# Graph layer with experts: source one-hots in batches of 16 edge chunks, in 64 by 50, with the degree matmuls in a ring behind them

## What was changed

Each source is split into its low 6 bits (64 values) and the rest (50 values). For 16 chunks at a time, VectorE makes both one-hots with one compare each, against a row of numbers, from source values that are stored in pairs. The one-hots go to a ring of 4 batches; TensorE runs the 16 degree matmuls of a batch when it is there, into a 64 by 50 sum, and gives the slot back. Batches 0 to 3, 4 to 6, 7 to 11 and 12 to 25 stand before, between and behind the weight-range, window-start and round-number chains, on both engines. ScalarE takes the root of the sum in two instructions, one for each half of the partitions, and no longer waits for the degree scale before it copies turned rows. VectorE normalises the first five tiles before it waits for the root.

```diff
+    DL = 64
+    DH = 2 * NT
+    DB = 16
+    DR = 4
...
-        lowh = early(P, [NCH], F16)
-        highh = early(P, [NCH], F16)
-        highhot = early(P, [NT, NCH], F16)
+        srclow = early(P, [NCH, 2], F16)
+        srchigh = early(P, [NCH, 2], F16)
+        srclows = early(P, [DR * DB, DL], F16).rearrange("p (r c) l -> p r c l", r=DR)
+        srchighs = early(P, [DR * DB, DH], F16).rearrange("p (r c) l -> p r c l", r=DR)
...
+        DCUT = (4, 7, 12)
...
             act.wait_ge(s_deg, 1)
-            act.activation(deg[:], bank[7][:, 0:NT], ACT.Sqrt, bias=1.0).then_inc(s_sqrt, 1)
+            halves = bank[7][0:DL, 0:DH].rearrange("p (t h) -> p t h", h=2)
+            for h in range(2):
+                act.activation(deg[h * DL:(h + 1) * DL, :], halves[:, :, h], ACT.Sqrt, bias=1.0).then_inc(s_sqrt, 1)
...
-            act.wait_ge(s_rs, 1)
             feature_loop(act, copy_rows, copy_features)
...
-            dve.tensor_scalar(lowI[:], srcI[:], P - 1, None, ALU.bitwise_and)
-            link(dve.tensor_scalar(highI[:], srcI[:], 7, None, ALU.arith_shift_right))
-            dve.tensor_copy(lowh[:], lowI[:])
-            link(dve.tensor_copy(highh[:], highI[:]))
-            for j in range(NT):
-                dve.tensor_scalar(highhot[:, j, :], highh[:], iotaf[:, j:j + 1], None, ALU.is_equal).then_inc(s_hots, 1)
+            dve.tensor_scalar(lowI[:], srcI[:], DL - 1, None, ALU.bitwise_and)
+            link(dve.tensor_scalar(highI[:], srcI[:], 6, None, ALU.arith_shift_right))
+            twice = lambda a: a.unsqueeze(2).to_broadcast([P, NCH, 2])
+            dve.tensor_copy(srclow[:], twice(lowI[:]))
+            link(dve.tensor_copy(srchigh[:], twice(highI[:])))
+
+            def source_onehots(first, end):
+                for b in range(first, end):
+                    if b >= DR:
+                        dve.wait_ge(s_hotu, b - DR + 1)
+                    for hot, val, c in ((srclows, srclow, DL), (srchighs, srchigh, DH)):
+                        shape = [P, DB, c // 2, 2]
+                        last = dve.tensor_tensor(hot[:, b % DR, :, :].rearrange("p w (c b) -> p w c b", b=2),
+                                                 iotah[:, 0:c].rearrange("p (c b) -> p c b", b=2).unsqueeze(1).to_broadcast(shape),
+                                                 val[:, b * DB:(b + 1) * DB, :].unsqueeze(2).to_broadcast(shape), ALU.is_equal)
+                    last.then_inc(s_hots, 1)
+
+            source_onehots(0, DCUT[0])
             dve.wait_ge(s_wrow, 1)
...
-            with dve.Fori(0, P // 32) as i:
-                for u in range(32):
-                    j = i * 32 + u
-                    dve.tensor_scalar(lowhot[:, bass.ds(j, 1), :].rearrange("p o c -> p (o c)"), lowh[:],
-                                      iotaf[:, bass.ds(j, 1)], None, ALU.is_equal).then_inc(s_hots, 1)
-
+            source_onehots(DCUT[0], DCUT[1])
             dve.wait_ge(s_wb, 1)
...
             dve.tensor_copy(startI[:], startc[:]).then_inc(s_idx, 1)
 
+            source_onehots(DCUT[1], DCUT[2])
             dve.wait_ge(s_strow, 1)
...
             dve.tensor_copy(roundsI[:], small[:, 7:8]).then_inc(s_rounds, 1)
+            source_onehots(DCUT[2], NCH // DB)
...
             layernorm_root(0)
-            dve.wait_ge(s_sqrt, 1)
+            for q in range(5):
+                normalise(0, 0, q)
+            dve.wait_ge(s_sqrt, 2)
             link(dve.reciprocal(rs[:], deg[:]))
...
             dve.wait_ge(s_rs, 1)
-            for q in range(5):
-                normalise(0, 0, q)
...
             last.then_inc(s_wrow, 1)
+            mm(bank[7][0:DL, 0:DH], zerosh[:, 0:DL], zerosh[:, 0:DH], start=True, stop=False)
+
+            def degrees(first, end):
+                for b in range(first, end):
+                    pe.wait_ge(s_hots, b + 1)
+                    for c in range(DB):
+                        last = mm(bank[7][0:DL, 0:DH], srclows[:, b % DR, c, :], srchighs[:, b % DR, c, :],
+                                  start=False, stop=False)
+                    last.then_inc(s_hotu, 1)
+
+            degrees(0, DCUT[0])
             pe.wait_ge(s_ws, 1)
...
+            degrees(DCUT[0], DCUT[1])
             pe.wait_ge(s_start, 1)
...
-            pe.wait_ge(s_hots, NT + P)
-            mm(bank[7][:, 0:NT], zerosh[:], zerosh[:, 0:NT], start=True, stop=False)
-
-            for c in range(NCH):
-                mm(bank[7][:, 0:NT], lowhot[:, :, c], highhot[:, :, c], start=False, stop=False)
-            mm(bank[7][:, 0:NT], zerosh[:], zerosh[:, 0:NT], start=False, stop=True).then_inc(s_deg, 1)
+            degrees(DCUT[1], NCH // DB)
+            mm(bank[7][0:DL, 0:DH], zerosh[:, 0:DL], zerosh[:, 0:DH], start=False, stop=True).then_inc(s_deg, 1)
```

More of the change, by code:

```diff
@@ L107, in gnn_moe @@
         arena = sb("arena", [P, ARENA], F16)
-        lowhot = arena[:, 0:P * NCH].rearrange("p (j c) -> p j c", c=NCH)
         AT = arena[:, 0:2 * NT * BT * P].rearrange("p (t a c) -> p t a c", t=2 * BT, a=NT)
@@ L307, in gnn_moe @@
         s_hots = sem("source_onehots_ready")
+        s_hotu = sem("source_onehots_used")
         s_deg = sem("degrees_in_psum")
```

## The program it belongs to

```python
def _L0_gnn_ref(x, W, edge_index):
    N = x.shape[0]
    loops = jnp.arange(N, dtype=edge_index.dtype)
    src = jnp.concatenate([edge_index[0], loops])
    dst = jnp.concatenate([edge_index[1], loops])
    deg = jax.ops.segment_sum(jnp.ones_like(src, dtype=x.dtype), src, num_segments=N)
    deg_rsqrt = jax.lax.rsqrt(deg)
    vals = deg_rsqrt[src] * deg_rsqrt[dst]
    h = x @ W.T
    msgs = vals[:, None] * h[dst]
    out = jax.ops.segment_sum(msgs, src, num_segments=N)
    return out
...
x = x + _L0_gnn_ref(_layernorm(x, axis=-1), L0_gnn_W, edge_index)
x = x + _L0_ffn_ref(_layernorm(x, axis=-1)[None], L0_ffn_router_w, L0_ffn_w1, L0_ffn_b1, L0_ffn_w2, L0_ffn_b2)[0]
```

## Where the time went without the edit

| what | before |
| --- | --- |
| median of 3 runs | 593.33 us |
| profiled execution, its own time | 593.71 us |
| its span in the trace | 591.8 us |
| busy: TensorE matmul / VectorE / ScalarE / GpSimd | 393.6 / 421.4 / 246.7 / 171.3 us |
| low one-hots, line 898, x128 | 30.5 us busy |
| high one-hots, line 880, x25 | 6.3 us busy |
| chain that ended last: degree matmuls, line 1328 | 5% of the span |
| chain that ended last: low one-hots, line 898 | 4% of the span |

### One profiled run, no edit

How to read it: one execution, slowest core, us unless ns; L and a number is a source line. 1 busy time by engine, 2 the same in 40 slices (tenths; PEclk the granted TensorE clock), 3 DMA queues, 4 the chain that set the end, 5 groups by cost and what they waited for, 6 DMA issues and landing times.

```text
span 591.8 us, 12693 instructions
## 1 busy us (share of the span) xinstructions
PE 393.6 (67%) x3866; PEld 334.9 (57%) x3866; DVE 421.4 (71%) x1029; ACT 246.7 (42%) x626; POOL 171.3 (29%) x213
## 2 busy tenths in 40 slices
PE   3100199893569999999999965544008899999300
PEld 1000099672458999999998854543007667777200
DVE  4999840566997988999965788877993555555276
ACT  0790000693674455555540022236106667677200
POOL 4210130356200000000000010676752788655400
PEclk9999965797758999999999965555556999999855
DMA  7200000000585595674559120232335677766296
GB/s 217 76 14 0 4 26 1 2 0 14 126 183 97 114 132 101 138 134 112 114 116 297 40 92 0 73 109 91 124 119 89 132 136 145 145 133 129 81 393 225
DMA packets 141510, 63.26 MB, mean 107 GB/s; under 512 B 122426, under 2 KB 134400, under 8 KB 141324
## 3 DMA queue, kind: packets, MB, share of 16 engines
q1 hardware_dynamic: 131660, 48.33, 35.9%
q0 software_dynamic: 5760, 14.14, 7.6%
q10 hardware_dynamic: 4032, 0.03, 0.6%
HBM read 16.99 MB, written 18.76 MB: 60 GB/s over the span
## 4 chain that ended last, share of the span: by engine, by line
PE 53%; DVE 25%; issue 6%; DMA 5%; SPq 4%; ACT 3%; POOL 2%; DVEq 1%; POOLq 0%; ACTq 0%
PE bank L1358 23%; PE bank L1471 6%; PE bank L1483 6%; PE bank L1376 5%; PE bank L1328 5%; DVE arena L898 4%; PE bank L1344 4%; DMA arena<-arena 3%; SPq L529 3%; DVE X L1275 2%; DVE X L1277 2%; DVE emax L1143 1%; PE bank L1334 1%; POOL dispatched_rows L670 1%; PE bank L1416 1%
## 5 line engine op out<-in xcount | busy, mean ns | idle before, releaser
L1358 PE MATMUL bank<-arena 128*128 128x256 f16 x1250 | 150.6, 274 | 1.6 <-DMA arena<-arena 1.6
L1358 PEld LDWEIGHTS bank<-arena 128*128 128x128 f16 x1250 | 119.0, 98 | 15.3 <-issue 1.9
L743 ACT ACTIVATE arena<-bank 128x400 f16<-128x400 f32 x200 | 88.1, 508 | 82.8 <-PE bank L1376 77.4
L1030 DVE SCALAR_TENSOR_TENSOR X<-bank,rsdown,X 128x256 f32<-128x256 f32 x125 | 58.1, 480 | 31.7 <-PE bank L1358 31.7
L1471 PE MATMUL bank<-arena 128*128 128x128 f16 x672 | 61.6, 230 | 27.8 <-DMA arena<-dispatched_rows 24.6
L1471 PEld LDWEIGHTS bank<-arena 128*128 x672 | 49.4, 100 | 40.0 <-issue 30.1
L679 POOL DMA_INDIRECT expert_rows<-arena x56 | 57.2, 1022 | 44.1 <-DVE arena L1256 32.8
L1376 PE MATMUL bank<-second,arena 128*128 128x100 f16 x800 | 57.8, 223 | 16.7 <-DVE second L1021 12.1
L670 POOL DMA_INDIRECT dispatched_rows<-arena x50 | 49.8, 995 | 43.9 <-DVE arena L1130 27.4
L1376 PEld LDWEIGHTS bank<-second,arena 128*128 128x128 f16 x800 | 49.9, 106 | 21.9 <-ACT arena L743 11.1
L1021 DVE TENSOR_TENSOR arena<-iotah,second 128x2048 f16<-128x2048 f16 x50 | 60.8, 1217 | 1.5 <-PE bank L1376 1.4
(11 more groups left out here) (276 smaller groups left out, 541.2 us busy)
## 6 DMA issues: line engine op xcount, KB each, us to landing
arena<-expert_rows SPq DMA_DIRECT2D x5, 1280.0 KB, 12.2
second<-in_L_ffn_w SPq DMA_DIRECT2D x16, 256.0 KB, 3.9
X<-in_x SPq DMA_DIRECT2D x4, 768.0 KB
out<-X SPq DMA_DIRECT2D x4, 640.0 KB
dispatched_rows<-arena SPq DMA_DIRECT2D x9, 130.0 KB
arena<-in_L_ffn_b SPq DMA_DIRECT2D x1, 1024.0 KB, 5.6
arena<-dispatched_rows SPq DMA_TRANSPOSE x56
expert_rows<-arena POOLq DMA_INDIRECT x56
```

Of the source, the lines that this page charges most:

```text
L743: act.activation(CNT[:, t % 2, :].rearrange("p (a d) -> p a d", a=NT)[:, :, g * SD:(g + 1) * SD], bank[g % CB][:, 0:NT * SD].rearrange("p ...
L1030: dve.scalar_tensor_tensor(X[:, a, :], half_slot(n), rsdown[:, a:a + 1], X[:, a, :], ALU.mult, ALU.add).then_inc(s_aa, 1)
L1358: last = mm(half_slot(n), AT[:, d % (2 * BT), c * BT + q, :], H[:, s, d, :], start=(j == 0 and s == 0), stop=(j == BT - 1 and s == 1))
```

## Forecast, written ahead of the run

VectorE was taken to bound the prologue: 27.8 + 0.4 + 28.9 + 13.5 = 70.6, with waits 71.3, TensorE's end 72.6 instead of 105.78 us. Of 33 us earlier, 32 was kept: 561.3 us, range 558.5 to 566.

## Measured

The edit saved 5.8% of the run time.

The changed kernel takes 558.82 us (median of 4 runs, 558.0 to 559.85) against 593.32 us before: a ratio of 0.942, 95% interval 0.9406 to 0.9434, that is 34.5 us less. Run once more on another occasion it took 558.58 us beside 593.79.

A forecast was written before the change was run, and what follows sets the result against it.

The forecast's parts named there:

- VectorE sets the end of the prologue: Prologue: with degree matmuls under the one-hots, VectorE's summed work ends at 71.3 us and the prologue ends with it.
- The step of a batch: VectorE's one-hots in the prologue: 1024 plus 800 elements, an estimated 1.11 us a batch, 28.9 us for 26 batches.
- the chains of 13.5 us: VectorE's other prologue work between 27.80 and 81.86 us, besides one-hots and waiting for TensorE; forecast to stay at 13.5 us.
- the 0.7 us allowed for waits: VectorE's prologue: some 0.7 us of waits, added to its end at 70.6 us to give 71.3.
- The batches fill VectorE's waits: VectorE's prologue: its 3.9 us of waiting for TensorE now fills with one-hots.
- TensorE keeps up, at 68 ns a degree matmul: Degree matmuls in the prologue: 68 ns each as before, 1.08 us a batch, so TensorE keeps up with VectorE.
- The tail of 1.3 us: End of the prologue: TensorE's last batch and closing matmul end about 1.3 us after VectorE, at 72.6 us.
- "I keep 32" of 33 us: First feature transposes come 33 us earlier; 32 kept as the gain, as features may wait briefly for the degree scales.
- The removed waits ahead of the feature stage: Start of the feature stage: first five normalised rows are ready, so transposes follow at once, at 72.6 instead of 105.78 us.
- The feared ways: Prologue: a milder miss through slower matmuls, 564 us, and the strongest way to slower, about 596 us; chance of slower 0.02.
- A matmul of 95 ns from 50 moving columns: Milder miss in the degree matmuls: 95 ns each, TensorE ends the prologue 3 us later, kernel 564 us; no chance of its own.
- Compares above 1.2 ns an element: VectorE's one-hots: broadcast compares lose their rate, take 58 us, TensorE lags behind the ring, about 596 us; slower 0.02.

## Review

### Why the prediction was right, and where its reasons were not

The forecast was 561.3 us in a range of 558.5 to 566; measured were 558.82 us with the change and 593.32 without it, close to the low end of the range. The main cause of the 34.5 us: the feature stage starts 34.7 us earlier (71.1 for 105.8 us into the trace) and nothing behind it gives that back. A kernel with the new one-hots and matmuls, but in the old order, took 567.25 us and shows the parts. Its degree matmuls begin 8.3 us earlier than before, as the one-hots are done earlier; the matmuls take 14.1 us where they took 28.3; and the gap of 1.8 us between them and the first transpose is gone. These 24.3 us at the first transpose (26 by the medians) need no overlap. The other 10.4 us at the first transpose (8.4 by the medians) are the overlap and the interleaving of batches and chains.

Both parts of the work became cheaper, each for its own reason. VectorE writes fewer one-hot elements for an edge, 64 + 50 for 128 + 25, at much the same pace: 0.58 ns an element before (36.8 us for 153 x 416), 0.61 after (28.8 us for 114 x 416). TensorE's operands lie packed: with a packed 128 by 26 a degree matmul took 28 ns, where 128 by 25 with columns 416 elements apart took 68. So it is the packing that made the matmuls cheaper, and not the narrower weights.

- **VectorE sets the end of the prologue: held.** The forecast summed its work to an end at 71.3 us; it came at about 70.0. The step of a batch was put at 1.11 us and is 1.09; the chains of 13.5 us stayed, and the 0.7 us allowed for waits was not used. With half of the degree matmuls left out the step stayed 1.09 us. With a split of 128 by 26, 2464 elements instead of 1824 in a batch, the step was 1.42 us and the kernel took 568.07 us.
- **The batches fill VectorE's waits: held.** The wait of 3.9 us was predicted as filled. With all chains ahead of all batches VectorE waited 0.68, 3.88 and 3.87 us and the kernel took 566.96 us.
- **TensorE keeps up, at 68 ns a degree matmul: right conclusion, wrong price.** The forecast carried the 28.18 us of before over as 68 ns for each of 416, and so saw the overlap as the way to win them. In the old order the new matmuls took 14.04 us, 34 ns each; inside the batches of the changed kernel 16 take 1.05 us. So half of the 28 us went by cheaper matmuls, and only the other half was left to hide. It did not change the sum, since VectorE sets the end either way, but the explanation missed here. The conclusion was in part luck: 1.08 us against a step of 1.11 leaves little room, and no row of the kernel before had a packed matmul of 64 by 50 columns.
- **The tail of 1.3 us: held.** The last batch's matmuls and the closing one end about 1.2 us after VectorE, and transposes start at 71.1 where 72.6 was forecast.
- **"I keep 32" of 33 us: mis-sized.** No wait for the degree scale came. The scale is there at 72.8 us and ScalarE's first use of it is at 74.4. The stage from the first transpose to the start of the rounds went from 34.1 to 33.3 us besides: its first 5 us had a granted clock of 0.54 before and 0.69 after. This 1 us and the 1.5 us at the first transpose make up the 2.5 us by which the forecast was too long.
- **The removed waits ahead of the feature stage: no price of their own.** The forecast only let the transposes follow at once, which closes the gap of 1.8 us that the kernel before had there. Put back alone, the waits cost 4.2 us (562.74 against 558.58 us on the same chip), 2.4 of it at the first transpose and 0.9 more by the start of the rounds, under a clock that rose later. What makes the other 0.9 us was not tried.
- **The feared ways did not come.** A matmul of 95 ns from 50 moving columns would have made the batches TensorE's; the price of 3 us put on it was too small, as 14 last batches of 1.52 instead of 1.11 us make an estimated 5.7. Compares above 1.2 ns an element would have doubled VectorE's part; they took 0.6 ns (1.09 us for 1824). In the 596 us put on that way the longer compares are 29 us, and the rest, for a TensorE that lags, had no working.

The Trainium skill's page "VectorE: DVE Perf Modes", section "The perf-mode tier table", has a two-tensor operation on bf16 values in SBUF at twice the plain rate, 1224 ns for 2048 elements against 2293 in fp32. The 2048-element compare of f16 values in a later stage of the kernel before took 1217 ns and agrees, and so do the 554 to 694 ns for 800 to 1024 elements in the batches.

One thing is open: with half of the degree matmuls left out the timed runs had a median of 555.6 us, 3 us less than the changed kernel, while the trace of that kernel starts its transposes only 0.4 us earlier and ends no earlier.

### What to carry to other kernels

Where one engine makes all of something before another uses it, sum the making engine's own work and waits: that is the end after an overlap, and it does not matter how near the other engine comes to it. But price the other engine's instructions anew as well; a change of layout can halve them, as it did here, and then the overlap is worth only the half that is left. Look at the waits of the making engine too: with the matmuls under the one-hots but all other chains ahead of them, the kernel took 566.96 us, about as long as the kernel with no overlap at all (567.25). Count a removed wait at the head of a matmul stage for more than the gap it leaves: here the stage lost 0.9 us more than the 2.4 us of its start, while the granted clock rose later.

### What the runs showed of the hardware

**The layout and width of the weights.** A degree matmul took 68 ns before, with 128 weight columns that lay 416 elements apart and 25 moving ones that lay so too; 28 ns with 128 columns side by side and 26 moving ones ((0.60 - 0.18) / 15 in a batch of 16, from rows of the 128 by 26 kernel); and 34 to 55 ns with only 64 columns side by side and 50 moving. With half the weight columns and twice the moving ones the matmul was slower, not faster. The rows of the weight loads alone have a median of 172 ns for the 128 columns 416 elements apart, 104 for 128 side by side, and 113 for 64 side by side in their best stretch. The Trainium skill, page "TensorE: Matmul & The Clock Gate", section "Weight-path perf modes — Fast Weight Load (FWL) and DoubleRow", has the fast load on when there are 128 weights that are not FP32; the loads of 104 ns for 128 columns against 113 for 64 agree with it, and no run here separates the weight columns from the moving ones in the time of the matmul. By the same section a step between columns of up to 1,024 elements keeps the fast load; the loads of 172 ns at a step of 416 speak against its full speed there, and the measurement decides.

**The same pace at two granted clocks.** The weight loads of 16 matmuls of 64 columns took 0.93 us at a granted clock of 1.00 (29.4 to 33.8 us) and at 0.50 (57 to 70 us). The 80 matmuls that followed at once on 4.1 us of f32 matmuls took 2.71 us, 34 ns each, and so did all 416 in the old-order kernel. These are the loads of the kernel after: the first from a batch that came after a wait, the second behind the f32 work.

```profile
29.47 0.93 PEld L1333 LDWEIGHTS bank<-second 128*64 128x64 f16 x16 [3.62 <-DVE second L894]
...
46.83 2.61 PEld L1333 LDWEIGHTS bank<-second 128*64 128x64 f16 x80 [0.32 <-issue]
```

With all chains ahead of all batches the column stands at 1.00 from 51 to 84 us. The first transposes behind the batches take 1.54 us there all the same, as in the changed kernel at 0.50; in the old-order kernel, also at 1.00, five of them take 0.77. The row with all chains first, then the row of the old-order kernel:

```profile
79.33 1.54 PE L1355 MATMUL bank<-identf,xn 128*128 128x128 f32 x6
```

```profile
81.48 0.77 PE L1356 MATMUL bank<-identf,xn 128*128 128x128 f32 x5
```

So the column of the granted clock alone does not tell the pace of a matmul. The 34 ns of a degree matmul were seen only where these matmuls followed on the f32 ones without a wait; why is not shown. In the old-order kernel the clock stayed at 1.00 through the 14 us of degree matmuls. In the kernel before it fell to 0.50 some 4 us after they had begun, and their pace did not change: 54 matmuls began between 75.7 and 79.3 us and 343 between 79.8 and 102.9, 68 ns apart in both. So the matmuls with columns 416 elements apart cost the same at either level.
